# Graph attention with layer norm: q and k of all three column chunks first, slice by slice of the contraction, and new orders on every queue

### Which function is being tuned?

```python
# per graph: x is 128 x 384, adj 128 x 128; 12 heads of 32
q, k, v = x @ Wq.T, x @ Wk.T, x @ Wv.T + bv          # split into heads
scores = einsum('bqhd,bkhd->bhqk', q, k) * 384 ** -0.5 + (adj + adj)
row_nonzero = any(scores != 0, axis=-1)              # rows all zero get weight 0
p = nan_to_num(softmax(where(row_nonzero, scores, -inf)))
out = (p @ v) @ Wo.T + bo
x = layernorm(x + out)
```

### What was edited?

The first quad's chunk 2 of q and k is now also made by `project_first`. The weights of a slice arrive for all three chunks ahead of x's next slice, and all nine weight pieces are split by the same two helpers. v's weights are loaded earlier, and their high part is made on VectorE instead of ScalarE; chunk 2's low part is made on VectorE instead of GpSimd. Four of the six accumulations start in banks of their own (two of the score banks serve chunk 0). All lists of all engines are in a new order.

```diff
         def bank_of(stage):
-            if stage in (("q", 0, 0), ("k", 0, 0)):
-                return ps_o if stage[0] == "q" else ps_probsT
+            if stage[0] in ("q", "k") and stage[1] == 0 and stage[2] != 1:
+                return (ps_scores[2:] if stage[2] == 0 else (ps_o, ps_probsT))[stage[0] == "k"]
             return ps_proj[stages.index(stage) % 2]
...
-            for c in range(CK):
-                load_x0(c)
-                load_w(0, c)
-            for c in range(CK):
-                load_w(1, c)
+            load_x0(0)
+            load_w(0, 0)
+            load_w(1, 0)
+            load_w(2, 0)
+            load_x0(1)
+            load_w(0, 1)
+            load_x0(2)
+            load_w(0, 2)
+            load_w(1, 1)
+            sp.dma_start(wv_raw, w_v).then_inc(wv_loaded, DMA)
+            load_w(1, 2)
             load_adj(0)
-            sp.dma_start(w_third_raw, w_third).then_inc(w_third_loaded, DMA)
-            sp.dma_start(wv_raw, w_v).then_inc(wv_loaded, DMA)
+            load_w(2, 1)
+            load_w(2, 2)
...
             warm_up(WARM)
             project_first(0, 0)
+            project_first(1, 0)
+            project_first(2, 0)
             project_first(0, 1)
             project_first(0, 2)
-            project_first(1, 0)
+            project_first(1, 1)
             scores(0)
-            project_first(1, 1)
             project_first(1, 2)
+            project_first(2, 1)
+            project_first(2, 2)
+            project_v(0)
             turn_probs(0)
-            project_q(0, 2)
             scores(1)
-            project_k(0, 2)
+            project_v(1)
             turn_probs(1)
-            project_v(0)
+            project_v(2)
             turn_probs(2)
+            project_v(3)
+            turn_probs(3)
             scores(2)
...
# ScalarE
-            def wv_high_parts():
-                act.wait_ge(wv_loaded, DMA)
-                act.activation(w_hi[:, 2, :, :], wv_raw, ACT.Copy).then_inc(wv_high, 1)
...
             x0_high(0)
             w_high_part(0, 0)
+            w_high_part(1, 0)
+            w_high_part(2, 0)
             x0_high(1)
             w_high_part(0, 1)
             x0_high(2)
             w_high_part(0, 2)
-            w_high_part(1, 0)
             w_high_part(1, 1)
             keep_q(0, 0)
             w_high_part(1, 2)
-            w_third_high()
+            w_high_part(2, 1)
+            w_high_part(2, 2)
+            keep_q(0, 1)
             exponentials(0)
-            keep_q(0, 1)
-            wv_high_parts()
             exponentials(1)
+            keep_q(0, 2)
+            x1_high_part(0)
+            x1_high_part(1)
+            exponentials(2)
             copy_probs(0)
-            x1_high_part(0)
-            keep_q(0, 2)
-            exponentials(2)
+            wo_high_parts()
+            x1_high_part(2)
             copy_probs(1)
             exponentials(3)
...
# VectorE
+            def wv_high_parts():
+                dve.wait_ge(wv_loaded, DMA)
+                dve.tensor_copy(w_hi[:, 2, :, :], wv_raw).then_inc(wv_high, 1)
...
# GpSimd
-            w_third_low()
+            wv_low()
             fold_scores(0, 0)
-            wv_low()
+            split_x1(0)
             fold_scores(0, 1)
-            split_x1(0)
+            split_x1(1)
             fold_scores(1, 0)
...
```

More of the change, by code:

```diff
@@ L23, with graph_attention_layernorm @@
 Z = 4
-def graph_attention_layernorm(nc, x_turned, x_rows, adj, w_qk, w_third, w_v, w_o, bv, bo, out):
+def graph_attention_layernorm(nc, x_turned, x_rows, adj, w_qk, w_v, w_o, bv, bo, out):
     GRAPHS, N, C = out.shape
@@ L46, in graph_attention_layernorm @@
     cells += [(4, 1), (5, 1), (4, 2), (5, 2), (6, 1), (6, 2), (7, 1), (7, 2)]
[L49 to L52, removed]
+    stages = [("q", 0, 1), ("k", 0, 1), ("v", 0), ("v", 1), ("v", 2), ("v", 3), ("k", 1, 0), ("q", 1, 0),
+              ("k", 1, 1), ("q", 1, 1), ("q", 1, 2), ("k", 1, 2), ("v", 4), ("v", 5), ("v", 6), ("v", 7), ("out", 0),
+              ("out", 1), ("out", 2), ("out", 3), ("out", 4), ("out", 5), ("out", 6), ("out", 7)]
     with ExitStack() as ctx:
@@ L119, in graph_attention_layernorm @@
         w_qk_raw = flat(neg_scores[1])[:, 0:2 * CK * 2 * P].rearrange("p (t c n m) -> p t c n m", t=2, c=CK, n=2)
-        w_third_raw = folded[:, 0:2 * CK * P].rearrange("p (n c m) -> p n c m", n=2, c=CK)
+        w_third_raw = folded[:, 0:2 * CK * P].rearrange("p (c n m) -> p c n m", n=2, c=CK)
         wo_raw = z_sb[:, 0:CK, :]
@@ L129, in graph_attention_layernorm @@
         x0_loaded = [sem(f"x0_loaded{c}") for c in range(CK)]
-        w_loaded = [[sem(f"w_loaded{t}_{c}") for c in range(CK)] for t in range(2)]
-        w_third_loaded = sem("w_third_loaded")
+        w_loaded = [[sem(f"w_loaded{t}_{c}") for c in range(CK)] for t in range(CK)]
         wv_loaded, wo_loaded = sem("wv_loaded"), sem("wo_loaded")
@@ L141, in graph_attention_layernorm @@
         w_high, w_split = sem("w_high"), sem("w_split")
-        w_third_hi, w_third_split = sem("w_third_hi"), sem("w_third_split")
         wv_high, wv_split = sem("wv_high"), sem("wv_split")
@@ L179, in of_head @@
             return x[:, j, :]
+        w_order = [(0, 0), (1, 0), (2, 0), (0, 1), (0, 2), (1, 1), (1, 2), (2, 1), (2, 2)]
         def bank_left(stage):
@@ L193, in chunk_columns, with w_raw @@
             return w[:, 0:2, c, t * P:(t + 1) * P]
-        def third_columns(w):
-            return w[:, 0:2, :, 2 * P:C]
+        def w_raw(t, c):
+            return w_qk_raw[:, t, c] if t < 2 else w_third_raw[:, c]
         def w_count(t, c):
-            return CK * t + c + 1
+            return w_order.index((t, c)) + 1
         def normalised(G):
@@ L223, in load_w @@
             def load_w(t, c):
-                sp.dma_start(w_qk_raw[:, t, c], w_qk[t, c]).then_inc(w_loaded[t][c], DMA)
+                sp.dma_start(w_raw(t, c), w_qk[t, c]).then_inc(w_loaded[t][c], DMA)
             def load_x0(c):
@@ L282, in _ @@
             sp.dma_start(wo_raw, w_o).then_inc(wo_loaded, DMA)
-            load_adj(1)
-            sp.dma_start(bo_row[:, :], bo.to_broadcast([P, C])).then_inc(bo_loaded, DMA)
             load_xb(0)
             load_xb(1)
+            sp.dma_start(bo_row[:, :], bo.to_broadcast([P, C])).then_inc(bo_loaded, DMA)
             save_weights(0)
             save_blocks(0)
+            load_adj(1)
+            spread_weights(0)
+            place_blocks(0)
             save_blocks(1)
-            place_blocks(0)
-            spread_weights(0)
+            save_weights(1)
             place_blocks(1)
-            save_weights(1)
             save_blocks(2)
+            spread_weights(1)
             save_blocks(3)
+            save_weights(2)
             place_blocks(2)
-            spread_weights(1)
-            save_blocks(4)
-            save_weights(2)
             place_blocks(3)
             spread_weights(2)
+            save_blocks(4)
             save_weights(3)
@@ L305, in _ @@
             save_weights(4)
+            spread_weights(4)
             store(0)
-            spread_weights(4)
             store(1)
@@ L330, in fold_scores @@
                 if folds == 1:
-                    pool.wait_ge(w_third_split, 1)
+                    pool.wait_ge(w_split, len(w_order))
                 pool.wait_ge(biased, HALF * folds)
@@ L346, in split_x1 @@
                                    ALU.subtract).then_inc(x1_split, 1)
[L348 to L353, removed]
             def wv_low():
@@ L396, in _ @@
             pool.wait_ge(consts_set, 3)
-            w_third_low()
+            wv_low()
             fold_scores(0, 0)
-            wv_low()
+            split_x1(0)
             fold_scores(0, 1)
-            split_x1(0)
+            split_x1(1)
             fold_scores(1, 0)
-            split_x1(1)
             split_x1(2)
+            add_bo(0)
             fold_scores(1, 1)
-            add_bo(0)
+            fold_scores(2, 0)
             add_bo(1)
-            fold_scores(2, 0)
             add_bo(2)
+            add_bo(3)
             fold_scores(2, 1)
-            wo_low()
             low_heads(0)
+            add_bo(4)
+            add_bo(5)
             fold_scores(3, 0)
             fold_scores(3, 1)
+            wo_low()
+            fold_scores(4, 0)
             low_heads(1)
-            add_bo(3)
-            fold_scores(4, 0)
             fold_scores(4, 1)
+            add_bo(6)
             low_heads(2)
-            add_bo(4)
+            add_bo(7)
             fold_scores(5, 0)
-            add_bo(5)
+            fold_scores(5, 1)
             normalise(0)
-            add_bo(6)
-            fold_scores(5, 1)
             low_heads(3)
@@ L429, in _ @@
             low_heads(4)
-            add_bo(7)
             normalise(2)
@@ L482, in project_q_or_k @@
                 w, col = (0 if kind == "q" else 1), slice(t * P, (t + 1) * P)
-                pe.wait_ge(*(w_third_split, 1) if t == CK - 1 else (w_split, w_count(t, CK - 1)))
```

(173 more changed lines are left out.)

### Where does the old version spend its time?

The page is one execution under the profiler, slowest core; times in us unless marked ns, Lnnn a source line. Parts: engine busy times, 40 slices in busy tenths (PEclk is TensorE's granted clock), DMA queues, the critical chain, the costliest instruction groups (busy, mean ns, idle before and its releaser), DMA issues.

```text
span 89.5 us, 2380 instructions; the slowest of 8 cores (86.7 to 89.5 us)
## 1 busy us (share of the span) xinstructions
PE 81.0 (91%) x732; PEld 68.6 (77%) x732; DVE 65.5 (73%) x293; ACT 63.6 (71%) x239; POOL 60.2 (67%) x77
## 2 busy tenths in 40 slices
PE   5993899999999999999999999999999999999600
PEld 5960777877898897887788789889799989889500
DVE  0070706693697799567899959999999999898840
ACT  5241617199979999999998996688919969324630
POOL 3000000778998599996699817999498999988850
PEclk9999759999999999999999999999999999999997
DMA  0959999999930000644652454500054330202434
GB/s 12 289 108 268 232 266 290 272 298 340 317 162 31 0 7 2 239 120 141 151 204 55 113 177 116 124 11 0 9 138 109 120 88 0 99 0 88 161 123 156
DMA packets 11297, 12.17 MB, mean 136 GB/s; under 512 B 1812, under 2 KB 8980, under 8 KB 11284
## 3 DMA queue, kind: packets, MB, share of 16 engines
q1 hardware_dynamic: 11284, 12.01, 45.4%
HBM read 9.04 MB, written 2.97 MB: 134 GB/s over the span
## 4 chain that ended last, share of the span: by engine, by line
POOL 36%; PE 19%; ACT 18%; issue 14%; DMA 7%; SPq 1%; POOLq 1%; DVE 1%; ACTq 0%
ACT probs L685 12%; POOL folded L335 9%; DMA neg_scores<-w_qk 7%; POOL xT_lo L367 6%; PE ps_proj L462 5%; POOL rstd L378 5%; POOL xb L325 4%; POOL folded L340 4%; PE ps_o L462 3%; PE ps_scores L511 2%; PE ps_probsT L462 2%; POOL z L387 2%; POOL w_lo L362 2%; POOL shift L382 2%; ACT probsT L694 2%
## 5 line engine op out<-in xcount | busy, mean ns | idle before, releaser
L685 ACT ACTIVATE probs<-neg_scores,neg_max 128x128 f32<-128x128 f32 x96 | 37.2, 396 | 3.1 <-DVE neg_max L830 3.1
L830 DVE CUSTOM_DVE_ANT_0 neg_scores<-ps_scores,adj_sb 128x128 f32<-128x128 f32 x96 | 21.2, 284 | 4.9 <-PE ps_scores L511 3.7
L685 ACT ACTIVATION_READ_ACCUMULATOR probs<-neg_scores,neg_max 128x1 f32 x96 | 18.8, 196 | 0.0
L448 PE MATMUL ps_proj<-w_hi,xT_hi 128*128 128x384 f32 x48 | 17.5, 364 | 0.2 <-DVE v_sb L814 0.2
L335 POOL TENSOR_TENSOR folded<-neg_scores 128x512 f32<-128x512 f32 x12 | 15.5, 1290 | 2.6 <-DVE neg_max L830 2.6
L450 PE MATMUL ps_proj<-w_lo,xT_hi 128*128 128x384 f32 x48 | 16.2, 337 | 0.0
L449 PE MATMUL ps_proj<-w_hi,xT_lo 128*128 128x384 f32 x48 | 16.1, 336 | 0.0
L694 ACT ACTIVATE probsT<-ps_probsT 128x512 f32<-128x512 f32 x19 | 11.2, 590 | 6.8 <-PE ps_probsT L523 6.7
L523 PE MATMUL ps_probsT<-ident,probs 128*128 128x128 f32 x76 | 11.7, 277 | 0.0
L350 POOL TENSOR_TENSOR w_lo<-folded,w_hi 128x768 fp32r<-128x768 f32 x1 | 1.8, 1830 | 14.0 <-ACT w_hi L662 14.0
L523 PEld LDWEIGHTS ps_probsT<-ident,probs 128*128 128x128 f32 x76 | 8.8, 140 | 2.3 <-issue 1.1
(11 more groups left out here) (79 smaller groups left out, 152.1 us busy)
## 6 DMA issues: line engine op xcount, KB each, us to landing
xb<-x_rows SPq DMA_DIRECT2D x2, 768.0 KB, 15.1
out<-z SPq DMA_DIRECT2D x8, 192.0 KB, 1.9
blocks_rest<-blocks SPq DMA_DIRECT2D x5, 256.0 KB, 2.2
probsT<-blocks_rest SPq DMA_DIRECT2D x20, 64.0 KB, 2.1
weightT<-weight_rest SPq DMA_DIRECT2D x20, 64.0 KB, 2.2
neg_scores<-x_turned SPq DMA_DIRECT2D x3, 256.0 KB, 3.3
neg_scores<-w_qk SPq DMA_DIRECT2D x6, 128.0 KB, 6.6
x_raw<-x_turned SPq DMA_DIRECT2D x1, 768.0 KB, 12.1
```

The source lines that it names most:

```text
L448: pe.matmul(dst, lhs_hi(c), rhs_hi(c), start=(c == 0), stop=False)
L685: ex = act.activation(of_head(probs[:, s % PROBS, :, :], s, j), scored, ACT.Exp, bias=neg_max[n][:, h:h + 1], scale=-1.0, accum_out=prob_s ...
L830: op = dve.tensor_tensor_reduce(neg_scores[n][:, h, :], ps_scores[j][:, i * N:(i + 1) * N], adj_sb[:, G, :], -2.0, NEG_INIT, ALU.add, ALU.min,
```

### How fast was the old version?

| | before |
|---|---|
| time, median of 3 runs | 89.72 us (89.16 to 97.81) |
| span of the profiled execution, slowest of 8 cores | 89.5 us (the cores: 86.7 to 89.5) |
| TensorE busy | 81.0 us, 91% |
| VectorE busy | 65.5 us, 73% |
| ScalarE busy | 63.6 us, 71% |
| GpSimd busy | 60.2 us, 67% |
| chain that ended last | GpSimd 36%, TensorE 19%, ScalarE 18%, issue 14%, DMA 7% |

### Did it help?

Run time went up by 8.7%.

| | before | after |
|---|---|---|
| time, median | 89.98 us (5 runs) | 97.52 us (5 runs, 97.33 to 97.83) |
| ratio after / before | | 1.0875, 95% interval 1.0812 to 1.0938 |
| span of the profiled execution, slowest core | 89.5 us | 95.6 us (time of that run 97.42 us) |
| TensorE busy | 81.0 us | 89.0 us |
| VectorE, ScalarE, GpSimd busy | 65.5, 63.6, 60.2 us | 69.9, 63.5, 58.2 us |

The change makes the kernel 8.75% slower.

The account below looks back on a forecast made before the run. Inputs bound the start, ScalarE the rest from about 18 us, TensorE's list full beside it. Of some 4 us gained, 1.2 count at the end: 89.7 - 1.2 = 88.5 us, 8 times in 10 between 86.2 and 90.8.

Parts of the forecast that it names:

- the clock may stay up over about 6 us at 0.7, worth some 1.5 to 2 us: Behind TensorE's early wait, two stretches at granted clock 0.68 and 0.75 may run faster, saving 1.5 to 2 us.
- TensorE's wait can be filled: At the start, 18 matmuls per slice of x fill most of TensorE's 1.84 us wait, if the extra weights land early.
- The slower way that the prediction named: Second weight piece no earlier than 8.69 us, first scores 3 to 5 us later: 91.5 us; slower by over 2%: 0.15.
- the first exponential comes no earlier than before: First burst's scores stand behind 36 projection matmuls, not 24, so the first exponential was expected no earlier.
- some 4 us gained early leave a third, 1.2 us, at the end: ScalarE's 1.2 us and TensorE's 3 us, some 4 together; later GpSimd and VectorE stages keep about a third, 1.2 us.
- the surest gain: In ScalarE's full stretch, v's high part moves to VectorE, which has some room; ScalarE loses 1.16 us of work.

Follow-up runs that it names:

- the late pause: The changed kernel with TensorE waiting, behind the first scores at about 15 us, until all nine weight pieces are split: 102.37 us, ratio 1.1349.

### Why was the prediction wrong?

Forecast were 88.5 us and a range of 86.2 to 90.8; measured were 97.52 us against 89.98, ratio 1.0875.

**The main cause.** The change fills a wait that TensorE had at about 7 to 9 us. With that wait filled by real matmuls, the granted clock of six of the eight cores in the profiled execution falls to 0.81 of the full one between 9 and 10.5 us and stays there to the end of the kernel (in the four other executions all eight cores had a mean of 0.822 to 0.833); TensorE, busy nearly throughout, then sets the time. The proof doesn't need the change: the kernel before, with eight matmuls on real data put into its wait and all else as it was, took 99.15 us instead of 89.78, the cores at a clock of 0.82. With eight matmuls on zeros in the same place it took 90.44 us, the clock at 0.98 or more. The changed kernel itself went from 97.52 to 91.11 us with eight matmuls on zeros at that point, the clock at 0.98 or more, and to 93.25 us with TensorE idle there for 2.56 us, no core at 0.82. What spares the clock in the filling with zeros, the data or the other type and width of these matmuls, was not separated; nor is it known why cores 0 and 1 were spared, just as busy at that point.

The Trainium skill, "TensorE: Matmul & The Clock Gate", section "Seeing it yourself", tells of a limiter of peak current that takes TensorE to 13/16 of its clock, holds it there while the load lasts, and isn't tripped by operands that are all zeros. By that rule, the traces agree: 13/16 is 0.8125, the windows show 0.81, and it lasts to the end. The runs with zeros in the wait fit it too, at 90.44 and 91.11 us and a clock near 1, though only those eight matmuls were on zeros. The page also has it take a whole die; in the profiled execution of the changed kernel cores 0 and 1 kept the full clock while cores 2 and 3 of the same die had 0.83, so here the measurement goes against it.

**The step that failed.** It was this one: "the clock may stay up over about 6 us at 0.7, worth some 1.5 to 2 us". That took a busier TensorE for one that keeps its clock, since the slowest core of before showed 0.68 and 0.75 behind its wait. Those low values were real, but they stood behind an idle engine and lasted some 3 us on one core, core 7; the seven others had nothing to win there. The opposite danger, a clock that falls to 0.81 once the wait is filled, was in no term and in none of the rivals, and it lasts for 85 us of 95. Two signs were there to be read. One of the three times before was 97.81 us, near what the changed kernel always takes (the clock of that run isn't known). And TensorE was busy for 91% of the span, so a loss of a fifth of its clock would show in the time.

**The step that TensorE's wait can be filled.** Right. On core 7 ScalarE began on the second weight piece at 5.71 us, not at 8.69, and TensorE was busy for all of 6 to 9 us:

```profile
5.71 0.42 ACT L656 ACTIVATE w_hi<-neg_scores 128x256 fp32r<-128x256 f32 x1 [0.68 <-DMA neg_scores<-w_qk]
```

The slower way that the prediction named, in which the weights land no earlier and the added matmuls run at 0.43 us each, didn't happen, and its 91.5 us was far below the 97.52 us measured.

**The step that the first exponential comes no earlier than before.** Right: on core 0 it starts at 16.49 us after and 15.38 before.

**The step that some 4 us gained early leave a third, 1.2 us, at the end.** It was mis-sized. Core 0 kept the full clock in both kernels, and ScalarE's timeline has the last exponential there, before and then after:

```profile
73.46 0.39 ACT L685 ACTIVATE probs<-neg_scores,neg_max 128x128 f32<-128x128 f32 x1
```

```profile
70.49 0.39 ACT L678 ACTIVATE probs<-neg_scores,neg_max 128x128 f32<-128x128 f32 x1
```

That is 3.0 us gained by then. Its last matmul starts at 81.88 us and not at 82.29, and its span is 87.4 us and not 87.8: 0.4 us is left of 3.0, and that is within the scatter: core 0 of the kernel before ended at 85.9 to 88.1 us in seven further runs. From 70 to 80 us its TensorE is busy for 9.26 us where before it was for 10.00; some 0.7 us of that stretch it waits for GpSimd's and VectorE's parts. That is less than what was lost, and which of the new late orders lost the rest wasn't tried. Core 1, the other spared one, ended at 86.8 us and before at 86.9. So where the clock was kept, the change gained nothing that can be measured, against the 1.3% forecast. By an estimate from these two cores the time would have come out near 90 us, inside the range, had the clock not fallen on any.

**The step that v's high part leaves ScalarE 1.16 us, "the surest gain".** ScalarE did get less work: on core 0 it was busy for 63.8 us before and 62.9 after. But on the cores with the low clock it then waits for TensorE, 12.1 us ahead of its copies on core 6 against 6.8 us on core 0, so there this gain can't shorten the time by itself.

### What carries over to other kernels?

Where all cores run TensorE nearly full, a wait at the start can be what keeps its clock: look at the granted clock first, core by core, and tell 0.50 (here behind an idle TensorE) from 0.81 (here behind a filled one). A change that fills TensorE should be tried beside a twin in which the new work is replaced by matmuls on zeros for the same time; if the twin keeps its clock, the difference of the two is the price of the clock (here 99.15 against 90.44 us). The best twin has matmuls of the same type and width, which those here had not.

### What did the runs show of the hardware that wasn't expected?

- The fall is settled early and is lasting: under 2 us of real matmuls at 7 to 9 us decided about the clock of the next 85 us. The later stages, with TensorE busy for 10.00 of 10 us, didn't bring the fall about in the kernel before (granted clock 1.00 on core 7 from 15 to 80 us). Nor did some 7 us of projection matmuls on real data, from 8.77 us on, in the changed kernel with eight matmuls on zeros ahead of them (1.00 on core 5). Why these don't set it off is open.
- A pause of 3.2 us behind the fall didn't lift it: core 0 was at the 1.2 GHz level from 20 to 22 us and at 0.81 again from 24 us on. A pause ahead of it did avoid it, at a price: 93.25 us with TensorE idle for 2.56 us, 91.11 us with it busy on zeros for 1.7. Part of that price is the 1.2 GHz level behind the idle pause, which core 7 shows at 10 to 12 us.
- Cores of one program and one run can differ: 87 us at full clock beside 95 us at 0.82. They do so in pairs. In each of the seven executions in which some cores fell to 0.80 to 0.83 and others didn't (one of the changed kernel, one of the kernel before with eight real matmuls more, five with the late pause), the spared cores were whole pairs out of 0 and 1, 2 and 3, 4 and 5, 6 and 7. What picks the pair is open.
